# Half of the second expert's weights placed by DMA instead of by ScalarE, in a kernel of a graph layer and a routed two-expert layer

## The edit

SyncE copies planes 2 and 3 of the second expert from `w_all` into `w_two` with one DMA per tile (128 partitions of 1 KB), and TensorE waits for it ahead of the second layer. ScalarE copies planes 0 and 1 alone, and waits for `h_made` instead of `y_made` before it. SyncE now goes tile by tile: weights of tile n, rows of tile n+6, and in every second tile one pad, while there are any. The numbers of the second experts come from a second read of the table.

```diff
+        w_loaded = [sem(f"w_loaded{i}") for i in range(4)]
...
-            def load_tiles(n):
-                _, first_rows = nc.values_load_multi_w_load_instructions(
-                    table[0:1, n:n + U, 0], engines=[sp_e.engine], min_val=0, max_val=DUMMY,
...
-                for k, row in enumerate(first_rows):
-                    g, old = Tile(n + k), n + k - RING
-                    if old >= 0:
-                        sp_e.wait_ge(stored[old % U], 16 * (old // U + 1))
-                    sp_e.dma_start(rows_in[:, g.slot, :], sorted_rows[bass.ds(row, P), :]).then_inc(tile_loaded[g.slot], 16)
+            def table_numbers(lo, hi, c, most):
+                _, numbers = nc.values_load_multi_w_load_instructions(
+                    table[0:1, lo:hi, c], engines=[sp_e.engine], min_val=0, max_val=most,
...
+            def load_tile(n, row):
+                if n == FULL:
+                    sp_e.wait_ge(pads_out, 16 * (NPAIR + 1))
+                if n >= RING:
+                    sp_e.wait_ge(stored[(n - RING) % U], 16 * ((n - RING) // U + 1))
+                sp_e.dma_start(rows_in[:, n % RING, :], sorted_rows[bass.ds(row, P), :]).then_inc(tile_loaded[n % RING], 16)
+
+            def load_weights(n, e):
+                if n >= U:
+                    sp_e.wait_ge(y_made, n - U + 1)
+                sp_e.dma_start(w_two[n % U][:, 1, 2:4, :].rearrange("p i h -> p (i h)"),
+                               w_all[:, bass.ds(e, 1), 2:4, :].rearrange("p e i h -> p (e i h)")).then_inc(w_loaded[n % U], 16)
...
-            for n in range(0, TILES, U):
-                if n == FULL:
-                    sp_e.wait_ge(pads_out, 16 * (NPAIR + 1))
-                load_tiles(n)
-                if RING <= n + U < RING + NPAIR:
-                    for q in range(n + U - RING, n + 2 * U - RING):
-                        pad(q)
+            AHEAD = 6
+            first_rows = table_numbers(0, AHEAD, 0, DUMMY)
+            for n in range(AHEAD):
+                load_tile(n, first_rows[n])
+            sp_e.wait_ge(dve_c, DVE_ALL)
+            for n in range(TILES):
+                if n % U == 0:
+                    seconds = table_numbers(n, n + U, 2, E - 1)
+                    if n + AHEAD < TILES:
+                        first_rows = table_numbers(n + AHEAD, min(n + AHEAD + U, TILES), 0, DUMMY)
+                load_weights(n, seconds[n])
+                if n + AHEAD < TILES:
+                    load_tile(n + AHEAD, first_rows[n + AHEAD])
+                if n % 2 == 0 and n < 2 * NPAIR:
+                    pad(n // 2)
...
             def place_weights(g):
-                after(act, y_made, g.n - (U - 1))
-                act.activation(w_two[g.out][:, 1].rearrange("p i h -> p (i h)"),
-                               w_all[:, bass.ds(experts[g.out], 1), :, :].rearrange("p e i h -> p (e i h)"),
+                after(act, h_made, g.n - (U - 1))
+                act.activation(w_two[g.out][:, 1, 0:2].rearrange("p i h -> p (i h)"),
+                               w_all[:, bass.ds(experts[g.out], 1), 0:2, :].rearrange("p e i h -> p (e i h)"),
                                ACT.Copy).then_inc(w_placed_too, 1)
...
             def second_layer(g):
+                pe.wait_ge(w_loaded[g.out], 16 * (g.out_lap + 1))
                 pe.wait_ge(hl_ready, g.n + 1)
```

More of the change, by code:

```diff
@@ L405, in _ @@
             sp_e.wait_ge(pads_out, 16)
-            def load_tiles(n):
-                _, first_rows = nc.values_load_multi_w_load_instructions(
-                    table[0:1, n:n + U, 0], engines=[sp_e.engine], min_val=0, max_val=DUMMY,
-                    skip_runtime_bounds_check_because="the table was made with rows of the sorted tensor alone")
-                for k, row in enumerate(first_rows):
-                    g, old = Tile(n + k), n + k - RING
-                    if old >= 0:
-                        sp_e.wait_ge(stored[old % U], 16 * (old // U + 1))
-                    sp_e.dma_start(rows_in[:, g.slot, :], sorted_rows[bass.ds(row, P), :]).then_inc(tile_loaded[g.slot], 16)
+            def table_numbers(lo, hi, c, most):
+                _, numbers = nc.values_load_multi_w_load_instructions(
+                    table[0:1, lo:hi, c], engines=[sp_e.engine], min_val=0, max_val=most,
+                    skip_runtime_bounds_check_because="the table was made with rows and experts that exist")
+                return {lo + k: v for k, v in enumerate(numbers)}
+            def load_tile(n, row):
[9 more added lines that the diff above has]
+                               w_all[:, bass.ds(e, 1), 2:4, :].rearrange("p e i h -> p (e i h)")).then_inc(w_loaded[n % U], 16)
             def pad(q):
```

## The computation

```python
def ffn(x, Wg, bg, bias, W1, b1, W2, b2):        # x: 8192 tokens x 128, W1: 8 x 128 x 256, W2: 8 x 256 x 128
    gate_logits = x @ Wg + bg + bias
    topk_vals, topk_idx = jax.lax.top_k(gate_logits, 2)
    topk_w = jax.nn.softmax(topk_vals, axis=-1)
    combine = (jax.nn.one_hot(topk_idx, 8) * topk_w[..., None]).sum(axis=1)
    h = jax.nn.relu(jnp.einsum('td,edh->teh', x, W1) + b1)
    y = jnp.einsum('teh,ehd->ted', h, W2) + b2
    return jnp.einsum('ted,te->td', y, combine)
# ahead of it, on 16 graphs of 512 nodes:
x = x + gnn(layernorm(x), adj, gamma, beta, W_self, W_neigh)
x = x + ffn(layernorm(x), Wg, bg, bias, W1, b1, W2, b2)
```

## Baseline

| | |
|---|---|
| median of 3 runs | 545.42 us (542.55 to 547.31) |
| profiled execution | 544.61 us, span 542.9 us, mean granted clock 0.831 |
| TensorE matmuls | 409.9 us busy (75%) |
| VectorE | 418.5 us busy (77%) |
| ScalarE | 374.3 us busy (69%) |
| GpSimd | 269.3 us busy (50%) |
| rows_in<-sorted_rows | 92 DMAs of 68 KB, 1.8 us from issue to landing |

### Its profile

The page is one execution under the profiler, slowest core; times in us unless marked ns, Lnnn a source line. Parts: engine busy times, 40 slices in busy tenths (PEclk is TensorE's granted clock), DMA queues, the critical chain, the costliest instruction groups (busy, mean ns, idle before and its releaser), DMA issues. The chain is left out here.

```text
span 542.9 us, 13459 instructions
## 1 busy us (share of the span) xinstructions
PE 409.9 (75%) x3661; PEld 320.2 (59%) x3661; DVE 418.5 (77%) x1539; ACT 374.3 (69%) x948; POOL 269.3 (50%) x459
## 2 busy tenths in 40 slices
PE   2885876777678677867976821499998999999991
PEld 2533654565456555655764520487787787878881
DVE  3468678977887798879787658288888898888892
ACT  4625675576656665765664530499999999999990
POOL 6304355665466556555655463144555554554552
PEclk9979588858785878687677765599999999999996
DMA  7913133413331333143101000223333222211100
GB/s 236 332 39 99 38 114 122 137 44 116 117 116 56 116 121 111 47 131 121 40 21 36 10 27 16 66 84 102 109 101 85 65 70 70 70 44 43 37 4 1
DMA packets 50132, 45.00 MB, mean 83 GB/s; under 512 B 5904, under 2 KB 39338, under 8 KB 50101
## 3 DMA queue, kind: packets, MB, share of 16 engines
q1 hardware_dynamic: 45110, 35.99, 22.1%
q0 software_dynamic: 4992, 8.68, 4.8%
HBM read 33.96 MB, written 12.51 MB: 86 GB/s over the span
## 5 line engine op out<-in xcount | busy, mean ns | idle before, releaser
L564 POOL DMA_INDIRECT out_dram<-yo,rows_in x92 | 92.5, 1006 | 100.5 <-DVE yo L1029 69.3
L722 ACT ACTIVATE w_two<-w_all 128x1024 f16 x92 | 105.0, 1141 | 0.0
L537 POOL DMA_INDIRECT sorted_rows<-pay,slot x64 | 64.0, 1000 | 27.1 <-issue 26.8
L1215 PE MATMUL bank_a<-th,w_two 128*128 128x128 f16 x368 | 67.5, 221 | 7.6 <-DVE tl L1011 6.0
L1016 DVE SCALAR_TENSOR_TENSOR hl<-bank_a,hh 128x512 f16<-128x512 f32 x92 | 63.3, 688 | 12.7 <-ACT hh L713 12.2
L1085 PE MATMUL bank_z<-adj_t,sxn 128*128 128x512 f32 x128 | 68.5, 685 | 0.0
L1217 PE MATMUL bank_a<-th,w_two 128*128 128x128 f16 x368 | 67.4, 221 | 0.0
L1216 PE MATMUL bank_a<-tl,w_two 128*128 128x128 f16 x368 | 67.3, 221 | 0.0
L703 ACT ACTIVATE tn<-rows_in 128x128 f32<-128x128 f32 x92 | 52.4, 570 | 17.9 <-DMA rows_in<-sorted_rows 17.8
L713 ACT ACTIVATE hh<-bank_a 128x512 f16<-128x512 f32 x92 | 61.7, 671 | 1.0 <-PE bank_a L1217 0.9
L1100 PE MATMUL bank_g<-w_neigh_s,z_t 128*128 128x128 f32 x128 | 26.8, 374 | 45.4 <-DVE z_t L806 45.4
(11 more groups left out here) (229 smaller groups left out, 1391.1 us busy)
## 6 DMA issues: line engine op xcount, KB each, us to landing
adj_s<-in_adj_dram SPq DMA_DIRECT2D x16, 1024.0 KB, 6.4
rows_in<-sorted_rows SPq DMA_DIRECT2D x92, 68.0 KB, 1.8
x_s<-in_x_dram SPq DMA_DIRECT2D x16, 256.0 KB, 2.8
xr_s<-in_x_dram SPq DMA_DIRECT2D x16, 256.0 KB, 2.7
sorted_rows<-blank_rows SPq DMA_DIRECT2D x29, 68.0 KB
out_dram<-yo,rows_in POOLq DMA_INDIRECT x92
w1f<-in_L_ffn_W_dram SPq DMA_DIRECT2D x1, 1024.0 KB
sorted_rows<-pay,slot POOLq DMA_INDIRECT x64, 2.3
```

The lines of the kernel that those rows point to most:

```text
L537: pool.indirect_dma_start(sorted_rows[:, :], bass.IndirectOffsetOnAxis(ap=slot[g.par][:, t:t + 1], axis=0), pay[g.par][:, t, :], None).the ...
L564: pool.indirect_dma_start(out_rows, bass.IndirectOffsetOnAxis(ap=rows_in[:, n % RING, TOKEN:TOKEN + 1].bitcast(I32), axis=0), yo[n % U][:] ...
L722: act.activation(w_two[g.out][:, 1].rearrange("p i h -> p (i h)"), w_all[:, bass.ds(experts[g.out], 1), :, :].rearrange("p e i h -> p (e i ...
L1215: pe.matmul(o, rest, th[g.par][:], start=True, stop=False)
```

## A guess before measuring

ScalarE was taken to bound the expert stage before, SyncE while there are pads: 52 slower tiles add 10 us, the last 36 give back 4, net +6, about 552 us, 8 in 10 between 535 and 563.

## On the chip

The edit cost 3.8% of the run time.

The changed kernel takes 566.05 us (median of 4, 563.24 to 570.18) against 546.37 us before. The ratio is 1.038, 95% interval 1.029 to 1.047: slower by 20 us. The profiled execution took 570.18 us, span 567.9 us.

The account below looks back on a forecast made before the run.

Parts of the forecast that it names:

- ScalarE bounds the kernel before, at 1.96 us a tile: Expert stage: ScalarE sets the pace, 92 tiles about 180 us; moving half the copy's columns frees about 0.45 us a tile.
- The engines behind cap the gain at 1.85 us a tile: Expert stage: TensorE busy 1.79 and VectorE 1.71 us a tile, with some waits 1.85 where nothing else holds it.
- SyncE becomes the limit while there are pads: First 56 tiles: SyncE needs 8.6 us for four tiles, 2.15 us a tile, more than the 1.96 before.
- Eight issues in four tiles cost 4.3 us: SyncE, first 56 tiles: eight issues per four tiles take 4.3 us; row loads are 0.53 us from one to the next.
- the sum: Expert stage: slow tiles add 10 us, the last 36 give back 4; net +6 us, about 552 us.
- Table reads 2.0 us and pads 2.3 us in four tiles: SyncE, first 56 tiles: two table reads of about 1.0 us and two pads of about 1.15 us per four tiles.
- Without pads SyncE needs 6.3 us for four tiles and is no limit: Tiles without pads: SyncE takes 6.3 us for four, 1.6 a tile; the last 36 tiles run at 1.85 us.
- The start is taken as nothing, 52 tiles at the slow pace: Start of expert stage: smaller lead costs nothing; some 52 tiles at 2.15 instead of 1.96 us add 10 us.

## Afterwards

### Why the prediction was right in direction and wrong in size

The main cause of the outcome: SyncE, which only issues DMAs, became the engine that sets the pace. Before, it spent 61.2 us of this stage waiting with its loads ahead of need. Now it needs 9.57 us for each group of four tiles in the first 56 tiles, where ScalarE had needed 7.84, and its weight issues waited only 2.4 us in the whole loop. Over these 56 tiles the weight issues lie 2.45 us apart (354.79 to 492.10 us), 0.49 more than the 1.96 of before: 27.4 us lost. The last 36 tiles, at 1.76 us, give back 7.2. The difference is 20.2 us, and the medians differ by 19.7. With the pads' rows read four at a time the first 56 tiles still took 2.13 us each, and the kernel was no faster than before (545.6 us against 544.2).

- *ScalarE bounds the kernel before, at 1.96 us a tile.* Right. With the half copy alone, and no DMA in its place, the kernel took 524.0 us instead of 544.2, and a tile 1.75 us on average. Half of the columns took the copy from 0.94 to 0.52 us, 0.42 freed where I had taken 0.45.
- *The engines behind cap the gain at 1.85 us a tile.* A little too slow: with the half copy alone they run at 1.75 on average and at 1.66 where nothing waits, and the last 36 tiles of the changed kernel ran at 1.76. The prediction took TensorE's busy time, 1.79 us a tile, for a floor and added waits. But that busy time shrinks with the pace: 116.19 us in 120, or 1.71 a tile at 68 tiles. The limit behind ScalarE is TensorE's matmuls and VectorE's five instructions, both without a gap at 1.66 us a tile. So the last 36 tiles gave back 7.2 us where 4 were forecast.
- *SyncE becomes the limit while there are pads.* Right, and this is the mechanism. With the pads' rows read four at a time, the same DMAs in the same order, the expert stage lost 17.5 us of its 20.2 us surplus (545.6 us in all). With one more read in 64 tiles it grew by 33.7 us. The new order of the loads alone left the stage at 196.3 us against 196.5.
- *Eight issues in four tiles cost 4.3 us.* This is the step that failed: the term is 5.1 us, and over 14 groups the missing 0.84 us make 11.8 us, most of the 14 by which the sum missed. The prediction priced the weight issue as a row's, 0.53 us from one to the next. A weight issue and the row issue behind it take 0.68 + 0.60 = 1.28 us, not 1.07. The weight issue holds SyncE for 0.49 us and the row issue that follows it for 0.45, where row loads alone had 0.33. The bytes are not the reason: with weight DMAs of 64 KB in place of 128 the issue took the same 0.49.
- *Table reads 2.0 us and pads 2.3 us in four tiles.* Nearly right: 2.0 and 2.43. A pad's read grew from 0.27 to 0.36 us beside the added transfers, and fell to 0.28 when their bytes were halved, which made the stage 5.7 us shorter. So the transfers' bytes have a part in the loss, but a small one.
- *Without pads SyncE needs 6.3 us for four tiles and is no limit.* Its work is 7.02 us, not 6.3, as much as the engines behind need for four tiles (4 x 1.75 = 7.0). The outcome was as forecast: in these tiles TensorE's matmuls waited for weights 0.5 us in all, and faster table reads for SyncE shortened the time from the 57th weight issue to the end by 0.6 us only. It is close, though: one more read in each of these tiles made a group 9.7 us.
- *The start is taken as nothing, 52 tiles at the slow pace.* That was too short: all 56 tiles with pads ran at it, and some groups were longer than 9.57 us, where one issue took 1.3 to 1.6 us (10.7 us for the first group). (2.45 - 2.39) x 56 = 3.4 us.

Together the sum came to +6 us where +20 were measured. Both sides of the sum were differences between large terms: 0.30 us more a tile than the 2.15 priced, on a surplus of 0.19, took the loss of the first 56 tiles from 10 to 27 us.

The Trainium skill, page "DMA: Bandwidth & Descriptors", section "Issuing engines are not separate DMA queues", says that starting DMAs on several engines saves only the sequencer's time to start them, "which is usually small relative to the DMA itself". By that rule the trace agrees for a single DMA (0.49 us of issue, 2.0 us to landing) and not for the pace: landings overlap, issues on one engine add up, and with their reads they made 2.39 us a tile.

The Trainium skill, page "DMA: Bandwidth & Descriptors", section "Latency and other measured facts", gives about 600 ns as the floor of a `tensor_load`. The traces show 268 ns for one number in the kernel before and 393 ns for four adjacent ones, so here the measurement decides.

### What to carry to other kernels

Before work goes to an idle queue engine, add up its instructions for one period as for a compute engine: each issue, each read of a number and each bounds assert at its own duration, and ask what it waited for before (61 us of waits for stores were all its slack). Data-dependent addresses are a large part of that sum, and reading adjacent numbers four at a time took 17.5 us out of this stage. When the terms of a period come within a tenth of the present pace, a price borrowed from another kind of DMA is not good enough for the sign or the size.

### What the runs showed of the hardware

- A read of four numbers by SyncE takes 0.86 to 0.96 us (medians) when they lie 12 bytes apart in SBUF, 0.53 us (median) from a table where they are adjacent, and 0.39 us from the adjacent pad rows. One number takes 0.27 to 0.36 us, and its bounds arithmetic and assert another 0.17.
- The duration of a read of one number varies with the weight DMAs beside it: a pad's read took 268 ns (median) without them, 276 with 64 KB of weights a tile and 364 with 128 KB. The mean DMA share alone doesn't order these: it was 0.35 before and 0.37 with the half copy alone, both at 268 ns, 0.35 at 276 and 0.41 at 364. What in the transfers does it isn't shown.
- The issue of a row load took 0.33 us in the kernel before and with the new order alone, but 0.45 us when it followed a weight DMA from SBUF to SBUF. Why isn't shown; a pad's issue went only from 0.34 to 0.36 us.
- GpSimd's indirect stores can start 1.29 us apart when results lie ready (439.69 and 440.98 us with the half copy alone). Mostly they start 1.65 us apart there, as VectorE's results do, each 1.14 us after the start of the VectorE instruction that makes the result.
- With the half copy alone TensorE's matmuls of a tile and VectorE's five instructions each fill 1.66 us without a gap.
